# Dense passes of a graph network: cell tiles as TensorE's weights, a ring of cells across passes, and the stages between passes moved inside

## The edit

The matmul of a dense pass swaps its operands: the tile of 128 x 128 cells is the weight, and the three parts of one source tile (interleaved by feature, 96 columns) stream past it, so that sums arrive with destinations on the partitions. DVE reduces the three parts straight from PSUM; the turning matmuls, `sum3` and ACT's evictions are gone, and the factor 4 moves into the split. The ring of cells lives across the passes, and the last loads of a pass fetch for the next. Even loads are issued by SP, odd ones by ACT, whose queue also waits for the overflow rows. The Chebyshev step, the second step and the last norm are run block by block inside the pass, when a block's sums are complete. The weights of the mixes are loaded once, in the norm stage ahead. The diff, cut:

```diff
-        def dense_pass(tag, table_sb, back):
-            N_R = len(ROUNDS)
-            SLICES = NJ // RUN
+        N_R = len(ROUNDS)
+        SLICES = NJ // RUN
+        PASS_LOADS = N_R * SLICES
+        def cell_ring(st, tag):
+            return [st.enter_context(nc.sbuf_tensor(f"cells_{tag}{b}", [P, RUN * RC * P], F8)) for b in range(SLOTS)]
+        def cell_load(sp, cells, n):
+            r, g = n % PASS_LOADS // SLICES, n % SLICES
+            w = len(ROUNDS[r]) * P
+            start = ROUNDS[r][0] * P * ROWS
+            rows = adj_flat[start:start + w * ROWS].rearrange("(p n) -> p n", p=P)
+            if n >= SLOTS:
+                sp.wait_ge(cells_used, n - SLOTS + 1)
+            sp.dma_start(cells[n % SLOTS][:, 0:RUN * w].bitcast(U8), rows[:, g * RUN * w:(g + 1) * RUN * w]).then_inc(cells_in[n % SLOTS], 16)
+        def dense_pass(tag, number, table_sb, back, cells, finish, more=False, normed=None):
+            LOAD0 = number * PASS_LOADS
             OV_R = (BT - 1) // RC
             OV_END = BT - OV_R * RC
             BACK_R = OV_R + 4
+            HELD = 4
+            assert RC % HELD == 0 and OV_END % HELD == 0 and HELD * 3 * D <= 512
             STEPS = ([("round", r) for r in range(BACK_R)] + [("cross", k) for k in range(BLOCKS)]
                      + [("round", r) for r in range(BACK_R, N_R)])
-            USE = {s: u for u, s in enumerate(STEPS)}
             with ExitStack() as st:
...
-                cells = [sb(f"cells{b}", [P, RUN * RC * P], F8) for b in range(SLOTS)]
-                part_sums = [sb(f"part_sums{b}", [P, RC * P]) for b in range(2)]
+                parts = sb("parts", [P, NJ, D, 3], BF16)
                 over = sb("over", [P, BT, D])
                 sums = sb("sums", [P, NS, D])
                 block_heads = sums[:].rearrange("p (t a) f -> p t a f", a=GRP // SUB)[:, :, 0, :]
-                acc = [st.enter_context(nc.psum_tensor(f"acc_{tag}{b}", [P, RC * P], F32)) for b in range(2)]
-                turned = [st.enter_context(nc.psum_tensor(f"turned_{tag}{b}", [P, 512], F32)) for b in range(2)]
+                acc = [st.enter_context(nc.psum_tensor(f"acc_{tag}{b}", [P, RC // HELD, 512], F32)) for b in range(2)]
+                crossed = [st.enter_context(nc.psum_tensor(f"crossed_{tag}{b}", [P, 512], F32)) for b in range(2)]
                 summed = agg[:, 0:NJ * D].rearrange("p (j f) -> p j f", f=D)
-                def cells_of(r, g):
-                    w = len(ROUNDS[r]) * P
-                    start = ROUNDS[r][0] * P * ROWS
-                    rows = adj_flat[start:start + w * ROWS].rearrange("(p n) -> p n", p=P)
-                    return rows[:, g * RUN * w:(g + 1) * RUN * w]
+                last_round = [(BT + (k + 1) * JB - 1) // RC for k in range(BLOCKS)]
...
                     @block.sync
                     def _(sp):
-                        for r in range(N_R):
-                            w = len(ROUNDS[r]) * P
-                            for g in range(SLICES):
-                                n = r * SLICES + g
-                                if n >= SLOTS:
-                                    sp.wait_ge(cells_used, at(cells_used, n - SLOTS + 1))
-                                sp.dma_start(cells[n % SLOTS][:, 0:RUN * w].bitcast(U8), cells_of(r, g)).then_inc(cells_in[n % SLOTS], 16)
+                        for n in range(SLOTS, PASS_LOADS + (SLOTS if more else 0), 2):
+                            cell_load(sp, cells, LOAD0 + n)
+                        if normed:
+                            write_blocks(sp, out, x_cur, 2, 2)
                     @block.tensor
                     def _(pe):
-                        def turn_sums(r):
-                            u = USE["round", r]
...
-                                last = nc.tensor.matmul(turned[u % 2][:, c * D:(c + 1) * D], part_sums[r % 2][:, c * P:(c + 1) * P],
-                                                        sum3[:], start=True, stop=True)
-                            last.then_inc(turned_made, 1)
                         def cross(k):
-                            u = USE["cross", k]
                             pe.wait_ge(over_summed, at(over_summed, 2))
-                            pe.wait_ge(turned_free, at(turned_free, u - 1))
...
+                            nc.tensor.matmul(crossed[k % 2][:, 0:JB * D], ocross_lo[:], spread[:, k * JB * D:(k + 1) * JB * D],
+                                             start=True, stop=True).then_inc(crossed_made, 1)
                         for r in range(N_R):
-                            w = len(ROUNDS[r]) * P
+                            m = len(ROUNDS[r])
                             if r >= 2:
                                 pe.wait_ge(evicted, at(evicted, r - 1))
                             for g in range(SLICES):
-                                n = r * SLICES + g
-                                pe.wait_ge(cells_in[n % SLOTS], at(cells_in[n % SLOTS], 16 * (n // SLOTS + 1)))
+                                n = LOAD0 + r * SLICES + g
+                                pe.wait_ge(cells_in[n % SLOTS], 16 * (n // SLOTS + 1))
                                 if r == 0 and g % 2 == 0:
                                     pe.wait_ge(split, at(split, g // 2 + 1))
                                 for i in range(RUN):
                                     j = g * RUN + i
-                                    for a in range(0, w, 512):
-                                        e = min(a + 512, w)
-                                        last = nc.tensor.matmul(acc[r % 2][:, a:e], parts[:, j, :], cells[n % SLOTS][:, i * w + a:i * w + e],
-                                                                start=(j == 0), stop=(j == NJ - 1))
+                                    moving = parts[:, j, :, :].rearrange("p f t -> p (f t)")
+                                    for c in range(m):
+                                        h = c % HELD
+                                        last = nc.tensor.matmul(acc[r % 2][:, c // HELD, h * 3 * D:(h + 1) * 3 * D],
+                                                                cells[n % SLOTS][:, (i * m + c) * P:(i * m + c + 1) * P], moving,
+                                                                start=(j == 0 and h == 0), stop=(j == NJ - 1 and (h == HELD - 1 or c == m - 1)))
                                 last.then_inc(cells_used, 1)
-                                if r >= 1 and g == 1:
-                                    turn_sums(r - 1)
                                 if r == BACK_R and 2 <= g < 2 + BLOCKS:
                                     cross(g - 2)
-                        turn_sums(N_R - 1)
                     @block.scalar
                     def _(act):
                         act.dma_start(dense_rows.rearrange("(p j) f -> p j f", p=P), table_sb[:]).then_inc(rows_out, 16)
-                        for r in range(N_R):
-                            w = len(ROUNDS[r]) * P
-                            act.wait_ge(cells_used, at(cells_used, SLICES * (r + 1)))
-                            if r >= 2:
-                                act.wait_ge(turned_made, at(turned_made, USE["round", r - 2] + 1))
-                            for a in range(0, w, 512):
-                                e = min(a + 512, w)
-                                last = nc.scalar.activation(part_sums[r % 2][:, a:e], acc[r % 2][:, a:e], ACT.Copy, scale=4.0)
-                            last.then_inc(evicted, 1)
-                            if r == BACK_R - 2:
+                        for n in range(SLOTS + 1, PASS_LOADS + (SLOTS if more else 0), 2):
+                            cell_load(act, cells, LOAD0 + n)
+                            if n == (BACK_R - 1) * SLICES + 1:
                                 act.wait_ge(over_out, at(over_out, 16 * NS))
                                 act.dma_start(back[:], ov_rows.rearrange("(p j) f -> p j f", p=P)).then_inc(over_back, 16)
+                            for k in range(BLOCKS):
+                                after = BACK_R * SLICES + 2 * k + 3 if last_round[k] < BACK_R else (last_round[k] + 1) * SLICES + 7
+                                if normed and last_round[k] < N_R - 2 and n == after:
+                                    norm_root(act, block_of(k), at(s_vdone, 1 + 2 * k))
+                        if normed:
+                            for k in range(BLOCKS):
+                                if last_round[k] >= N_R - 2:
+                                    norm_root(act, block_of(k), at(s_vdone, 1 + 2 * k))
...
                             x, rest = table_sb[:, js, :], summed[:, js, :]
-                            link(V.tensor_copy(parts[:, js, 0:D], x))
-                            link(V.tensor_tensor(rest, x, parts[:, js, 0:D], ALU.subtract))
-                            link(V.tensor_copy(parts[:, js, D:2 * D], rest))
-                            link(V.tensor_tensor(rest, rest, parts[:, js, D:2 * D], ALU.subtract))
```

(201 more changed lines are left out.)

63 lines of the change are left out of this document (14 added, 49 removed).

## The program it belongs to

```python
def unnL(f):
    return jax.ops.segment_sum((f * dinv)[src], dst, num_segments=n) * dinv
X0 = feat
X1 = -re_norm * unnL(X0) + X0 * (re_norm - 1.0)
Xi = -2.0 * re_norm * unnL(X1) + X1 * (2.0 * (re_norm - 1.0)) - X0      # Xs = [X0, X1, Xi]
return jax.nn.leaky_relu(jnp.concatenate(Xs, axis=1) @ W + b, 0.01)
```

## The kernel as it stood

| what | value |
|---|---|
| time, median of 3 runs | 14200.67 us (14190.86 to 14203.36) |
| the profiled execution's own time | 14208.18 us |
| its span | 14206.1 us |
| mean granted clock of TensorE | 0.73 |
| PE busy | 6852.8 us (48%) |
| PE weight loads busy | 4459.6 us (31%) |
| DVE busy | 5347.8 us (38%) |
| POOL busy | 7439.3 us (52%) |
| dense-pass matmuls (L550), one pass of five | 672.2 us, 3136 matmuls, 377 ns mean |
| packets of the SP and ACT queue q1 | 1346.33 MB |

### Its profile

One profiled execution on the slowest core, in us unless ns is written; L12 is line 12 of the kernel. 1 busy time (PEld: TensorE's weight loads), 2 busy tenths in 40 slices (PEclk: granted clock), 3 DMA queues, 4 the chain that ended last, 5 costly groups with the idle time before them and its releaser, 6 DMA issues. The chain is left out here.

```text
span 14206.1 us, 117996 instructions
## 1 busy us (share of the span) xinstructions
PE 6852.8 (48%) x43140; PEld 4459.6 (31%) x43140; DVE 5347.8 (38%) x7120; ACT 2102.2 (15%) x2527; POOL 7439.3 (52%) x7346
## 2 busy tenths in 40 slices
PE   1000001200002999999994000000299999999598
PEld 0000001200000444444442000000277777777444
DVE  4445457700001010010101333333288888888501
ACT  0111110000000000000000111111144444444100
POOL 4777776777777102030203777776655555553320
PEclk6555555555555999999995555555699999999799
DMA  4454552000002878678782111111111111111186
GB/s 152 168 185 161 180 179 65 0 0 0 0 0 73 297 264 301 235 270 289 272 294 61 40 40 40 40 40 27 24 31 31 31 33 36 31 31 28 58 299 244
DMA packets 516509, 1617.61 MB, mean 114 GB/s; under 512 B 234152, under 2 KB 316256, under 8 KB 424864
## 3 DMA queue, kind: packets, MB, share of 16 engines
q1 hardware_dynamic: 260032, 1346.33, 26.6%
q0 software_dynamic: 234368, 154.18, 5.8%
q10 hardware_dynamic: 21600, 110.00, 2.0%
HBM read 1262.50 MB, written 352.41 MB: 114 GB/s over the span
## 5 line engine op out<-in xcount | busy, mean ns | idle before, releaser
L197 POOL DMA_INDIRECT z_l<-table,idx_l x1568 | 1687.8, 1076 | 1308.8 <-DMA dir_p<-unit 814.3
L197 POOL DMA_INDIRECT g_l<-table_l,idx_l x1568 | 1648.9, 1052 | 511.1 <-issue 501.0
L1945 PE MATMUL p_r<-prod_k,ident 128*128 128x128 f32 x12544 | 1750.6, 284 | 184.5 <-DVE prod_k L2205 180.9
L847 POOL DMA_INDIRECT adj<-worth,sq x1568 | 1546.1, 986 | 545.8 <-issue 509.7
L197 POOL DMA_INDIRECT g_gat<-table,idx_gat x1568 | 1479.7, 944 | 513.3 <-issue 499.0
L1945 PEld LDWEIGHTS p_r<-prod_k,ident 128*128 128x128 f32 x12544 | 1604.6, 196 | 255.6 <-DVE prod_k L2205 223.6
L1003 PE MATMUL p_h<-wd,emb_s 80*128 80x128 f32 x392 | 104.2, 444 | 2009.0 <-ACT hid L1057 1843.7
L2205 DVE TENSOR_TENSOR prod_k<-p_t,h_l 128x512 f32<-128x512 f32 x1568 | 1071.3, 683 | 0.0
L1581 PE MATMUL pr<-diag,ones 128*128 128x256 f32 x2 | 1.2, 714 | 2110.1 <-DVE diag L1599 2110.1
L363 PE MATMUL pc_l<-spread,cross_lo 128*128 128x448 f32 x28 | 25.1, 1016 | 1852.0 <-DVE spread L367 1687.7
L2204 DVE TENSOR_TENSOR prod<-p_t,h_l 128x256 f32<-128x256 f32 x1568 | 659.6, 421 | 433.6 <-PE p_t L1937 414.0
(11 more groups left out here) (518 smaller groups left out, 13434.1 us busy)
## 6 DMA issues: line engine op xcount, KB each, us to landing
adj<-zeros SPq DMA_DIRECT2D x28, 7056.0 KB, 26.0
cells_cheb0a<-adj SPq DMA_DIRECT2D x140, 1344.0 KB
cells_cheb0b<-adj SPq DMA_DIRECT2D x140, 1344.0 KB
cells_cheb1a<-adj SPq DMA_DIRECT2D x140, 1344.0 KB
cells_cheb1b<-adj SPq DMA_DIRECT2D x140, 1344.0 KB
cells_l<-adj SPq DMA_DIRECT2D x140, 1344.0 KB
gat_rows<-prod_gat ACTq DMA_DIRECT2D x28, 952.0 KB, 3.8
g_l<-table_l,idx_l POOLq DMA_INDIRECT x1568
```

The lines of the kernel that those rows point to most:

```text
L197: return pool.indirect_dma_start(out=dest, out_offset=None, in_=table_ap, in_offset=bass.IndirectOffsetOnAxis(ap=index, axis=0))
L847: pool.indirect_dma_start(out=adj, out_offset=bass.IndirectOffsetOnAxis(ap=cell[:, t:t + 1], axis=0), in_=worth_u[:, t:t + 1], in_offset=N ...
L1945: last = nc.tensor.matmul(p_r[:], ident[:], prod_k[q % 2][:, :, :, k].rearrange("p g t w -> p (g t) w"), start=(k == 0), stop=(k == 15))
```

## Timing with the edit

Change in run time: -5.4%.

| | before | after |
|---|---|---|
| time, median of 8 runs | 14199.15 us (14189.59 to 14203.36) | 13434.24 us (13422.55 to 13460.55) |
| ratio | | 0.9464, 95% interval 0.9454 to 0.9475 |
| span of the profiled execution | 14206.1 us | 13430.0 us |
| mean granted clock of TensorE | 0.73 | 0.72 |

The kernel is 764.9 us faster; 13,170 us was predicted, 264 us less than measured. From a pass's first weight load to its last, the five passes took 700.2, 699.0, 699.4, 698.6 and 699.8 us before, 3,497.0 in all, and 570.7, 580.4, 570.9, 572.5 and 582.3 us after, 2,876.8 in all. So 620 of the 776 us between the two traces lie inside the passes.

A forecast was written before the change was run, and what follows sets the result against it. The prediction took PE's matmul pairs (494 us a pass) and cell transfers (476 us) as nearly equal bounds. At 525 us a pass it saved 875 us, plus 160 us outside, giving 13,170 us; 8 chances in 10 between 13,010 and 13,520.

The forecast's parts named there:

- The weight load hides: In a dense pass, each of 12,348 matmuls has its own weight load, which costs nothing beside its neighbour.
- The strongest way to be slower: In a pass, load and matmul don't overlap or cost 98 ns a pair: pass 1,220 us, kernel about 16,640; slower overall 0.05.
- The milder one: In a pass, pairs of weight load and matmul are issue-bound at 55 ns, giving a kernel of 13,940 us.
- 40 ns a pair: In a pass at full clock, weight load and 96-column matmul take 40 ns together, so a pass takes 494 us.
- 525 us a pass: Estimated dense pass time, as gathers and instruction loads share the DMA engines; 5 x 175 = 875 us saved.
- Cells at 425 GB/s: Cell transfers in a pass: 202.3 MB at the 418 to 430 GB/s reached around a pass's start.
- the bound of 476 us: Time for a pass's cell transfers, the other bound beside PE's 494 us.
- Outside the passes: Savings at boundaries (22 us at each of two), mixes (35 each), first passes (15 each) and end (32): 160 us counted.
- The fear that ScalarE's queue might hold cells back: ScalarE's queue may delay a cell load while waiting for overflow rows; so 160 us counted instead of about 170.

## Looking back

### Why the prediction was right, and 264 us too low

**What made the kernel faster.** Fewer columns stream through PE. With cells as weights 12,348 matmuls of 96 columns replace 3,136 of 512 (the 98 last of a pass have 256) and the f32 matmuls that turned the sums: 1.19 million columns a pass in place of 1.58. PE had set the pace before (700.4 us busy of 701), so a pass fell from 699.4 us to 575.4 us on average, 620 us of the 765. The proof is the run with a fourth, empty part, 128 columns a matmul: the rest of the change stayed, a pass took 697 us again and the kernel 14102.3 us, so that 668 us of the gain went, 606 of them inside the passes. (Another 30 us are the layer-2 stage, whose code is the same and which took 3,128.7 us there and 3,098.6 us here; the rest is mostly the wider split.) The ring across passes, the stages moved inside and the second queue are worth about 90 us by that run and about 129 us by the stretches outside the passes; of these the second queue gives nothing, for with all cell loads in SyncE's queue the kernel took 13422.5 us.

**The weight load hides: right.** The prediction had read that a weight load costs nothing beside its matmul from bursts of 14 bf16 matmuls of 98 columns with new weights each, 80 ns a pair at 1.2 GHz (granted clock 0.50). The step to other types and to full clock was untested then, and it held. The strongest way to be slower, 98 ns a pair because one load's record reads 98 ns, did not come: the records are as long as ever, but with a pair every 42.5 ns they overlap. The milder one, 55 ns a pair by issue, fell as well.

**40 ns a pair: the first mis-sized term.** Halving the time of the 1.2 GHz burst gave 40 ns; 42.5 ns was measured, with cell loads cut to 512 bytes a partition over 1,414 pairs without a pause. Two more widths show that the columns set it and a fixed part is added: 29.1 ns at 64 columns, 55.9 at 128, so 2.4 to 2.6 ns beyond columns / 2.4 GHz. The burst of 14 at half clock didn't show that part. It cost 2.5 ns x 12,348 = 31 us a pass. The Trainium skill's page "TensorE: Matmul & The Clock Gate", section "Back-to-back issue gap", gives N / 2.4 + 2.5 ns at full clock as the gap of isolated matmuls: 42.5, 55.8 and 29.2 ns for these widths, which the traces here meet within 0.1 ns even with a weight load in each pair. The same section says that such pairs sustain only about 81 ns at 128 columns; here they took 55.9 ns over a whole pass, so that sentence doesn't hold for this kernel, and the measurement decides.

**525 us a pass: the term that failed.** Beside the bounds of 494 us (PE) and 476 us (cells) 31 us were allowed for sharing. A pass took 575 us, 50 more, and both parts of the term were too small. Undisturbed, PE's own time was 532 us in place of 494 (12,348 x 42.5 ns and some 7 us around the f32 crossing matmuls and at the start): 38 of the 50 us. Then 43 us a pass came on top while cells were carried, in place of 31: the other 12. Of these 43 about 34 are "issue" in the profile, in which it shows nothing that PE waited for, and 6 are waits for cells (up to 11 in the last pass).

In the "issue" part PE stops at the end of 128 pairs, or of a multiple, for 0.2 to 2.1 us. With cell loads cut to 512 bytes a partition these pauses vanished (3.2 us in 400 us in place of 27.5) and the kernel took 13232.2 us, 202 us less. They vanished too when PE used up its instructions a quarter slower (128 columns, DMA share 0.81), and grew to 93.8 us in 400 when it used them faster (64 columns, share 0.98). So the supply of PE's own instructions was late where each block of 256 lasted 5.4 us or less and had to pass DMA engines that were 93 to 97% busy, mostly with cells. That the blocks are fetched through these engines is read from the instruction queue: 68 packets of 16.4 KB in the 400 us in which PE worked off 17,374 instructions. And each of the 30 pauses there ended 1.2 to 1.6 us after one of these packets, while a packet comes only every 6 us. The packets' own length did not grow (0.96 us, and 1.05 us with small cell loads); they started late. The trace doesn't show when one was asked for, so what exactly it queues behind stays open. The Trainium skill's page "Advanced Engine Details and Errata", section "ISA Cache", has cache lines of 16 KB or 256 instructions. The packets of 16.4 KB, one for 255 instructions, and the stops after 128 pairs agree with it.

**Cells at 425 GB/s: too high for a pass.** The 418 to 430 GB/s were read from windows of 4 us in which PE stood or began, and 427 GB/s was seen again between two passes afterwards. Within a pass at full demand, with 64 columns, the rate was 382 GB/s at share 0.98; at that rate 202.3 MB take 530 us. So the bound of 476 us was not reached over a pass; at 96 columns PE's own 532 us lay beside the 530. The Trainium skill's page "DMA: Bandwidth & Descriptors", section "Where 436 GB/s comes from", puts the HBM limit at about 358 GB/s per core, half of a stack's 716 GB/s. Here one core ran alone, and 382 GB/s over 400 us is above that: the figure did not bind.

**Outside the passes: 160 us predicted, about 129 measured.** The prediction's own terms add up to 176 us; it wrote about 170 and counted 160. Between passes 26 us were saved at each of two places (22 expected), at the end 36 (32), but at the mixes only 15 and 16 (35 each) and at the first and last pass 4 and 5 (15 each). The mixes kept most of their length because transposes and matmuls, one group every 2.87 us and 25 groups, fill 72 us of them; after the step and the weights were moved out, the first transpose came 5 us after the pass's last weight load in place of 16. The fear that ScalarE's queue might hold cells back has no sign in the runs: one queue or two made no difference.

**The sum.** 13,170 + 5 x 50 (pass 575 in place of 525) + 31 (outside the passes) = 13,450 us, within the spread of the unchanged stages (27 us) of the 13,434 measured.

### What to carry to other kernels

Count the columns that stream, not the matmuls. Here a weight load for every matmul cost nothing that could be seen at 64 columns or more, so the orientation with fewer streamed columns (and sums that land where they are needed) won. Short matmuls double as a load on instruction supply: before shrinking them further, look at how long 256 instructions last and how busy the DMA engines are with data meanwhile; here the next 13.4 ns a pair, from 96 to 64 columns, would have been 827 us over five passes and gave 118. And take a stream's rate from a long window at full demand, not from the first microseconds of a burst.

### What the runs showed of the hardware that was not expected

- TensorE paused between blocks of 128 pairs of weight load and matmul, up to 2.1 us at 42.5 ns a pair (3.2 us with all cells in one queue) and up to 4.3 us at 29.1 ns, in passes with a DMA share of 0.93 to 0.97; none at share 0.81 with 55.9 ns a pair, none at share 0.10 with 42.5 ns.
- Each of the 30 pauses in 400 us ended 1.2 to 1.6 us after the end of a 16.4 KB packet of the instruction queue. Such a packet took 0.96 us beside full cell traffic and 1.05 us almost without it.
- A weight load of 128 x 128 fp8 cells with new weights for every matmul hid under 64 bf16 columns: 29.1 ns a pair, 2.4 ns more than the columns at 2.4 GHz, though each load's record reads 98 ns.
- 427 GB/s over 9 us between two passes, but 382 GB/s over 400 us at nearly the same share (1.01 and 0.98). What takes the difference wasn't tried.
- One queue carried 362 GB/s as well as two carried 365.
